# Masked two-precision 3x3 convolution: bands of 8, 8, 4 and 8 row pairs, images prepared two ahead, scales first in the queue

## What was changed

The bands become 8, 8, 4 and 8 row pairs (448, 448, 224 and 448 columns). `rounded` and `mask` get two buffers each. While image n is multiplied, ScalarE rounds image n + 2 and spreads the masks of image n + 1 at the start of the body, and VectorE pools and chooses image n + 2; clipping, masking, row sums and differences are still those of image n + 1, now in one instruction for each precision instead of two (the first image keeps its two parts, now 3 and 4 rows of blocks). For the fast band the scaling of the low products is split in two (inner pair of banks, outer pair). Both activation scales come as one tensor, first in SyncE's queue, instead of two broadcast loads from ScalarE's. In the first image band 0's high products precede band 1's low products.

```diff
-    BANDS = 4
-    T_ROWS = PAIRS // BANDS
-    N = T_ROWS * W
+    BAND = ((0, 8), (8, 8), (16, 4), (20, 8))
+    BANDS = len(BAND)
+    N_MAX = 8 * W
-    CUT = (0, 4, BY)
+    CUT = (0, 3, BY)
-        rounded = {k: sb(f"rounded_{k}", [P, HW], I16) for k in "hl"}
+        rounded = {k: [sb(f"rounded_{k}{p}", [P, HW], I16) for p in range(2)] for k in "hl"}
-        mask = {k: sb(f"mask_{k}", [P, BY, W], F16) for k in "hl"}
+        mask = {k: [sb(f"mask_{k}{p}", [P, BY, W], F16) for p in range(2)] for k in "hl"}
...
         @block.sync
+            sp.dma_start(act_scales_sb[:, :], scales).then_inc(s_scales, 16)
             sp.dma_start(wraw["l"][:, :, :], w_low).then_inc(s_w["l"], 16)
...
             def step(i, p, load=True):
                 store(i, p, 0)
                 if load:
-                    load_after(i + p, 1 - p)
+                    load_after(i + 1, p)
                 store(i, p, 1)
...
         @block.scalar
+                if ahead > 0:
+                    masks(n + 1, 1 - p)
+                if ahead > 1:
+                    quantise("l", i + 1, p, 0)
+                low_scaled(n, 0)
+                if ahead > 1:
+                    quantise("l", i + 1, p, 1)
                 low_scaled(n, 1)
                 shared_tile(n, 0)
-                if after:
-                    quantise("h", *ahead, 0)
+                if ahead > 1:
+                    quantise("h", i + 1, p, 0)
                 shared_tile(n, 1)
-                if after:
-                    quantise("h", *ahead, 1)
+                if ahead > 1:
+                    quantise("h", i + 1, p, 1)
                 low_scaled(n, 2)
-                if after:
-                    act.wait_ge(s_chosen, n + 3)
-                    masks(n + 1, 0, BY)
                 low_scaled(n, 3)
                 shared_tile(n, 2)
                 shared_tile(n, 3)
...
         @block.vector
+                if ahead > 0:
+                    clip("l", m, mp)
+                    clip("h", m, mp)
+                    apply_mask("l", m, mp)
+                    apply_mask("h", m, mp)
+                    row_sums("l", m, mp)
+                if not early(n):
+                    dve.wait_ge(s_stored[p], 32 * i)
+                out_rows(n, p, 0)
+                if ahead > 0:
+                    row_sums("h", m, mp)
                 out_row(n, p, 1, 0)
+                if ahead > 0:
+                    differences("l", m, mp, 3)
                 out_row(n, p, 1, 1)
+                if ahead > 0:
+                    differences("h", m, mp, 3)
+                if ahead > 1:
+                    pool_blocks(i + 1, p)
+                    choose(n + 2)
+                out_rows(n, p, 2)
+                out_rows(n, p, 3)
```

More of the change, by code:

```diff
@@ L17, with conv_program @@
 BITS = {"h": (8, 8), "l": (4, 4)}
-def conv_program(nc, x, w_high, w_low, scale_high, scale_low, y):
+def conv_program(nc, x, w_high, w_low, scales, y):
     B, C, H, W = x.shape
@@ L40, in conv_program @@
     PAIRS = H // 2
-    BANDS = 4
-    T_ROWS = PAIRS // BANDS
-    N = T_ROWS * W
-    assert N <= 512
+    BAND = ((0, 8), (8, 8), (16, 4), (20, 8))
+    BANDS = len(BAND)
+    N_MAX = 8 * W
+    assert N_MAX <= 512 and sum(count for _, count in BAND) == PAIRS
     SUMS = PAIRS * PITCH + 2
-    CUT = (0, 4, BY)
+    CUT = (0, 3, BY)
     PART = [(CUT[q], CUT[q + 1]) for q in range(2)]
@@ L100, in conv_program @@
         warm = sb("warm", [P, 1], F16)
-        act_scale = {k: sb(f"act_scale_{k}", [P, 1], F32) for k in "hl"}
+        act_scales_sb = sb("act_scales", [P, 2], F32)
+        act_scale = {k: act_scales_sb[:, j:j + 1] for j, k in enumerate("lh")}
         inv_act = {k: sb(f"inv_act_{k}", [P, 1], F32) for k in "hl"}
@@ L164, in moving, with columns, fast_index, prepared @@
         def moving(k, p, band, row, dx):
+            t0, count = BAND[band]
             if row == "d1-d2":
-                return rows(inner[k][band][p], 1 + dx, INNER_PITCH, T_ROWS)
+                return rows(inner[k][band][p], 1 + dx, INNER_PITCH, count)
             if row in ("d0-d2", "d1-d3"):
-                return rows(outer[k][band][p], (row == "d1-d3") * PITCH + 1 + dx, 2 * PITCH, T_ROWS)
+                return rows(outer[k][band][p], (row == "d1-d3") * PITCH + 1 + dx, 2 * PITCH, count)
             if row is None:
-                return rows(rowsum[k][p], band * T_ROWS * PITCH + 1 + dx, PITCH, T_ROWS)
-            return rows(plane[k][p], (2 * band * T_ROWS + row) * PITCH + 1 + dx, 2 * PITCH, T_ROWS)
+                return rows(rowsum[k][p], t0 * PITCH + 1 + dx, PITCH, count)
+            return rows(plane[k][p], (2 * t0 + row) * PITCH + 1 + dx, 2 * PITCH, count)
+        def columns(band):
+            return BAND[band][1] * W
+        def fast_index(n, band):
+            return len(FAST) * (n - 1) + FAST.index(band)
+        def prepared(n, q=1):
+            return n + 1 + q
         def first_image(n):
@@ L182, in over_images @@
         def over_images(eng, body):
-            body(0, 0, True)
-            body(0, 1, True)
+            body(0, 0, 2)
+            body(0, 1, 2)
             with eng.Fori(1, B // 2 - 1) as i:
[L186 to L189, removed]
+                body(i, 0, 2)
+                body(i, 1, 2)
+            body(B // 2 - 1, 0, 1)
+            body(B // 2 - 1, 1, 0)
         TURN_BANKS = {"l": (3, 7, 3), "h": (4, 5, 3)}
@@ L247, in _ @@
                 step(i, 1)
[L248 to L251, removed]
+            for i in range(B // 2 - 2, B // 2):
+                step(i, 0, load=False)
+                step(i, 1, load=False)
             sp.wait_ge(s_stored[0], 32 * (B // 2))
@@ L312, in products @@
             def products(k, p, band, tile):
-                out = psum[:, BANK[band % 2][tile], 0:N]
+                out = psum[:, BANK[band % 2][tile], 0:columns(band)]
                 parts = [(row, mat + dx, dx) for row, mat in PRODUCTS[tile] for dx in range(3)]
@@ L320, in products, with wait_prepared @@
                 return last
+            def wait_prepared(signal, n, band):
+                if first_image(n):
+                    pe.wait_ge(signal, 1 if band == 0 else 2)
+                elif band == 0:
+                    pe.wait_ge(signal, prepared(n))
             def low(n, p, band):
@@ L324, in low @@
                 new = not (first_image(n) and band < 2)
+                wait_prepared(s_rowsum["l"], n, band)
+                if new:
+                    pe.wait_ge(s_shared, g - 1)
                 if fast(n, band):
@@ L336, in low @@
                     products("l", p, band, "M3").then_inc(s_low, 1)
[L337 to L349, removed]
+                else:
+                    products("l", p, band, "T")
+                    if new:
+                        pe.wait_ge(s_out, 2 * g - 3)
+                    products("l", p, band, "A")
+                    if new:
+                        pe.wait_ge(s_out, 2 * g - 2)
+                    products("l", p, band, "B").then_inc(s_low, 1)
             def high(n, p, band):
                 g = BANDS * n + band
-                if band % 2 == 0:
-                    pe.wait_ge(s_rowsum["h"], 2 * n + band // 2 + 1)
-                pe.wait_ge(s_scaled, g + 1)
+                wait_prepared(s_rowsum["h"], n, band)
                 if fast(n, band):
@@ L358, in high @@
                         pe.wait_ge(s_wT["h"], 3)
-                    pe.wait_ge(s_diff["h"], 2 * (len(FAST) * (n - 1) + FAST.index(band) + 1))
+                    pe.wait_ge(s_diff["h"], 2 * fast_index(n, band) + 2)
+                    pe.wait_ge(s_scaled_inner, fast_index(n, band) + 1)
                     products("h", p, band, "M1").then_inc(s_high, 1)
                     products("h", p, band, "M2")
+                    pe.wait_ge(s_scaled, g + 1)
                     products("h", p, band, "M0").then_inc(s_high, 1)
                     products("h", p, band, "M3").then_inc(s_high, 1)
-                    return
-                for tile in "TAB":
-                    products("h", p, band, tile).then_inc(s_high, 1)
+                else:
+                    pe.wait_ge(s_scaled, g + 1)
+                    for tile in "TAB":
+                        products("h", p, band, tile).then_inc(s_high, 1)
             pe.wait_ge(s_wq["l"], 3)
@@ L384, in body @@
                         sum_weights("h")
+                        high(n, p, 0)
                         low(n, p, 1)
+                        high(n, p, 1)
                     else:
@@ L403, in elements @@
         def elements(q):
+            if q is None:
+                return slice(0, HW)
             return slice(PART[q][0] * POOL * W, PART[q][1] * POOL * W)
@@ L413, in quantise @@
                 if first_image(n):
+                    part = elements(q)
                     if q == 0:
@@ L444, in _, with scale_banks @@
             quantise("h", 0, 0, 0)
[L445 to L449, removed]
+            masks(0, 0, 0)
+            for m in range(2):
```

(197 more changed lines are left out.)

121 lines of the change are left out of this document (56 added, 65 removed).

## What the kernel has to compute

```python
def _predictor_mask(x):                      # 8x8 blocks, per channel
    pooled = x.reshape(B, C, H // 8, 8, W // 8, 8).mean(axis=(3, 5))
    m = pooled >= 0.05
    return repeat(repeat(m, 8, axis=2), 8, axis=3)

x_high = where(mask, x, 1e-5)
x_low  = where(mask, 1e-5, x)
y = conv3x3(quant_act_uint(x_high, 0.02, 8 bits), quant_weight_per_oc(w_high, 8 bits)) \
  + conv3x3(quant_act_uint(x_low,  0.04, 4 bits), quant_weight_per_oc(w_low,  4 bits))
# x: 32 x 128 x 56 x 56 float32, w: 128 x 128 x 3 x 3, padding 1, stride 1
```

## The kernel as it stood

| | |
|---|---|
| median of three runs | 711.26 us |
| the profiled execution: its time, its span | 710.8 us, 709.0 us |
| TensorE (PE) busy | 649.0 us, 92% |
| VectorE (DVE) busy | 593.7 us, 84% |
| ScalarE (ACT) busy | 469.7 us, 66% |
| granted TensorE clock, mean | 0.997 |
| DMA, mean over the span | 147 GB/s |
| chain that ended last | PE 67%, DVE 26%, issue 3% |

### Its profile

One profiled execution on the slowest core, in us unless ns is written; L12 is line 12 of the kernel. 1 busy time (PEld: TensorE's weight loads), 2 busy tenths in 40 slices (PEclk: granted clock), 3 DMA queues, 4 the chain that ended last, 5 costly groups with the idle time before them and its releaser, 6 DMA issues.

```text
span 709.0 us, 11076 instructions
## 1 busy us (share of the span) xinstructions
PE 649.0 (92%) x3714; PEld 350.3 (49%) x3714; DVE 593.7 (84%) x956; ACT 469.7 (66%) x460; POOL 10.0 (1%) x30
## 2 busy tenths in 40 slices
PE   0699999999999999999999999999999999999996
PEld 0355554555555555545555554555555555555553
DVE  4987899888889888889888889888889988888963
ACT  3768667667667666766666766766766766766742
POOL 2300000000000000000000000000000000000000
PEclk9999999999999999999999999999999999999999
DMA  6234324434324434423444422443432443432122
GB/s 248 92 136 183 122 118 170 181 136 181 142 114 153 181 136 181 156 115 136 181 153 164 175 113 120 181 171 146 181 121 111 176 181 136 181 141 114 63 91 92
DMA packets 14553, 104.07 MB, mean 147 GB/s; under 512 B 1872, under 2 KB 1872, under 8 KB 10576
## 3 DMA queue, kind: packets, MB, share of 16 engines
q1 hardware_dynamic: 14256, 103.95, 38.5%
q10 hardware_dynamic: 288, 0.00, 0.0%
HBM read 52.56 MB, written 51.38 MB: 147 GB/s over the span
## 4 chain that ended last, share of the span: by engine, by line
PE 67%; DVE 26%; issue 3%; DMA 1%; ACT 1%; DVEq 1%; ACTq 0%
PE psum L317 67%; DVE plane_h L593 7%; DVE ybuf L656 5%; DVE ybuf L645 3%; DVE rowsum_h L611 2%; DVE upper L639 2%; DVE outer_l L623 2%; DVE inner_l L628 1%; DMA act_scale_h<-act_scale_high 1%; DVE pooled L566 1%; DVE rowsum_l L611 1%; DVE lower L639 0%; ACT wT_h L437 0%; ACT wT_l L437 0%; DVEq L592 0%
## 5 line engine op out<-in xcount | busy, mean ns | idle before, releaser
L462 ACT ACTIVATE psum<-psum,ratio 128x1176 f32<-128x1176 f32 (+1 forms) x128 | 165.4, 1292 | 179.5 <-PE psum L317 179.3
L317 PE MATMUL psum<-plane_l,wT_l 128*128 128x392 f16 x1164 | 219.6, 337 | 32.0 <-DVE ybuf L645 20.5
L317 PE MATMUL psum<-plane_h,wT_h 128*128 128x392 f16 x1164 | 219.5, 337 | 0.0
L317 PEld LDWEIGHTS psum<-plane_l,wT_l 128*128 128x128 f16 x1164 | 107.2, 96 | 138.5 <-DVE ybuf L645 32.4
L317 PEld LDWEIGHTS psum<-plane_h,wT_h 128*128 128x128 f16 x1164 | 112.2, 96 | 91.1 <-issue 1.6
L593 DVE TENSOR_TENSOR plane_l<-clipped_l,mask_l 128x1792 f16<-128x1792 f16 x64 | 62.3, 974 | 84.0 <-ACT mask_l L429 81.1
L656 DVE SCALAR_TENSOR_TENSOR ybuf<-psum,out_scale_h,shared 128x392 f32<-128x392 f32 x194 | 112.2, 618 | 10.1 <-ACT shared L469 8.7
L566 DVE TENSOR_REDUCE pooled<-xbuf 128x28 f32<-128x1792 f32 x64 | 111.2, 1777 | 0.0
L469 ACT ACTIVATE shared<-psum,bias,out_scale_h 128x392 f32<-128x392 f32 x128 | 86.2, 674 | 32.7 <-PE psum L317 32.7
L422 ACT ACTIVATE rounded_l<-xbuf,inv_act_l 128x1792 int16<-128x1792 f32 x64 | 101.9, 1592 | 7.7 <-DVE neg_q_eps_h L517 7.7
L422 ACT ACTIVATE rounded_h<-xbuf,inv_act_h 128x1792 int16<-128x1792 f32 x64 | 102.4, 1600 | 0.0
(11 more groups left out here) (78 smaller groups left out, 311.8 us busy)
## 6 DMA issues: line engine op xcount, KB each, us to landing
y<-ybuf SPq DMA_DIRECT2D x64, 784.0 KB, 3.3
xbuf<-x SPq DMA_DIRECT2D x31, 1568.0 KB, 7.6
xbuf<-x SPq DMA_DIRECT2D x1, 896.0 KB, 7.9
xbuf<-x SPq DMA_DIRECT2D x1, 672.0 KB, 10.1
wraw_l<-w_low SPq DMA_DIRECT2D x1, 576.0 KB, 5.7
wraw_h<-w_high SPq DMA_DIRECT2D x1, 576.0 KB, 8.9
act_scale_l<-act_scale_low ACTq DMA_DIRECT2D x1, 0.5 KB, 5.9
act_scale_h<-act_scale_high ACTq DMA_DIRECT2D x1, 0.5 KB, 8.2
```

The costliest lines, as they stand in the source:

```text
L317: last = nc.tensor.matmul(out, wT[k][:, mat, :], moving(k, p, band, row, dx), start=(k == "l" and j == 0), stop=(j == len(parts) - 1), ski ...
L462: nc.scalar.activation(banks, banks, ACT.Identity, scale=ratio[:, 0:1]).then_inc(s_scaled, 1)
```

## A guess before measuring

TensorE was taken to become the bound at 19.7 to 19.9 us an image, gaining 1.2 to 1.4 us over some 31 images, 37 to 43 us, with the start's gain taken back: 671 us, between 663 and 686.

## On the chip

Run time went down by 6.9%.

The changed kernel takes 662.34 us (median of 4 runs, 662.12 to 662.75) against 711.04 us for the kernel before (710.68 to 713.17): ratio 0.931, 95% interval 0.9291 to 0.9329. The profiled execution spans 660.5 us against 709.0.

The account below looks back on a forecast made before the run.

Parts of the forecast that it names:

- TensorE becomes the bound: Steady part: with early masks VectorE needs some 18.5 us an image, so TensorE, 20.0 us an image before, sets the time.
- The stalls, and 0.15 us at most for the refill after them: Steady part: TensorE's waits for VectorE to empty PSUM (10.3 us per 200) go, and pipeline refills, at most 0.15 us an image.
- The columns, 0.15 us an image: TensorE's columns per image fall from 44,688 to 44,352 with the new bands, 0.75% or 0.15 us.
- The start gains 1 to 2 us from the scales, and pooling image 2 within image 0 takes that back: Start: scales, awaited 9.37 us by VectorE, come first and gain 1 to 2 us; pooling image 2 (3.47 us) cancels it.
- VectorE's long stretch ahead of the first output rows could make it slower: Slower case, chance 0.04: PSUM emptying falls behind TensorE, giving 21.9 us an image, 735 us in all.
- The mask is late because pooling and choosing lie in the image that needs it, and because ScalarE makes it between two scalings: Steady part: claimed cause of VectorE's 24.0 us mask wait per 200 us; preparing one image earlier should have the mask ready.

## Afterwards

### Why the prediction was right in its main mechanism and wrong in two terms of its sum

The main cause, stated outright: the mask reached VectorE too late, and the change makes it early. Before, VectorE stood 24.0 us of every 200 waiting for ScalarE's mask; that put the emptying of PSUM behind TensorE and cost 1.40 us an image. After, neither wait is left, and TensorE is busy 200.00 us of 200. With the masks alone made late again, and all else of the change kept, the kernel took 713.54 us, about as slow as before, with VectorE waiting 3.2 us an image for the mask. With bands of 7 row pairs again and the masks early, it took 667.74 us.

- **TensorE becomes the bound.** Right. VectorE has 18.2 us of work in an image of 19.57 us (18.5 was forecast), and its remaining waits are for TensorE.
- **The stalls, and 0.15 us at most for the refill after them.** This is the first term that was too small, and the forecast gave no row for it; no run shows a refill as such, but more stall than the idle times say. The forecast took TensorE's 189.67 busy us in 200 as its work, 20.0 us an image. But the busy time holds part of the stalls: the two were written as 0.39 and 0.69 us idle and lengthened the distance between matmuls by 0.55 and 0.85. So 0.32 us of each image's busy time was stall, not 0.15, and the work was 19.7 us (21.11 - 1.40). The forecast gave 19.7 to 19.9 us an image after; it is 19.57. The saving is 1.54 us, not 1.2 to 1.4, and it comes 30 times, not 31: 46.2 us where 37 to 43 were forecast.
- **The columns, 0.15 us an image.** Right, a little less: 19.69 us with bands of 7 and 19.57 with the new ones, both without stalls, 0.12 us an image. Put into the kernel before alone, the bands took 697.79 us, because there they also shorten the late mask's stall, from 1.40 to 1.00 us an image. The two parts overlap; the gains of each alone may not be added.
- **The start gains 1 to 2 us from the scales, and pooling image 2 within image 0 takes that back.** Both halves missed, and this is the second term: nothing was forecast, and image 1 began 2.3 us earlier (48.10 against 50.41). The scales first are worth more: with the two broadcast loads put back, VectorE's first instruction went from 2.52 to 9.08 us, TensorE's first matmul from 9.20 to 14.41, image 1's first matmul from 48.10 to 55.69, and the kernel took 669.88 us. Of these 7.6 us, 5.2 are the later first matmul, and 2.4 are matmuls of image 0 at the lower clock (granted 0.88 from 20 to 30 us, against 1.00). And what took part of the gain back is not the pooling of image 2 in the main but the order of VectorE's steps before it. TensorE's first matmul came 5.5 us earlier than before the change (9.20 against 14.69), image 1 only 2.3. The sums that make the fast band's weights now stand behind both clips of image 1 and band 1's rows; TensorE waits 4.16 us for them in image 0 (0.48 before), and then works at the lower clock for a while (granted 0.59 from 36.69 to 40.85 us). With these sums moved ahead of the clips alone, and the pooling left where it is, image 1 began 4.4 us earlier and the kernel took 658.36 us. With both terms the gain was 48.5 us of span (46.2 + 2.3), where 37 to 43 were forecast.
- **VectorE's long stretch ahead of the first output rows could make it slower.** Did not happen with early masks: band 0's rows are written from 310.82 us, and their next user, the second product of band 2, starts at 314.72. That the danger was real is shown by the kernel with the masks made late: there the same rows came at 315.53, behind band 2's first product (314.86), and TensorE waited 0.95 us for them.
- **The mask is late because pooling and choosing lie in the image that needs it, and because ScalarE makes it between two scalings.** The trace of the kernel before bears out the second reason and not the first:

```profile
312.06 0.19 DVE L577 TENSOR_SCALAR chosen<-pooled 128x49 f16<-128x49 f32 x1 [0.20 <-DVE pooled L566]
...
316.87 1.22 ACT L462 ACTIVATE psum<-psum,ratio 128x1176 f32<-128x1176 f32 x1 [2.43 <-PE psum L317]
318.01 0.61 ACT L429 ACTIVATE mask_l<-chosen,one 128x392 f16<-128x392 f16 x1
```

The choice was there at 312.25 us, and the mask was begun at 318.01, behind a scaling of band 2 for which ScalarE stood idle 2.43 us, from 314.44. Made in that idle time, the mask would by estimate have been there at 315.05 (314.44 + 0.61), before VectorE asked for it at 316.07 (318.74 - 2.67). So moving the mask up in ScalarE's order may have been enough; no run makes the masks early with the old pooling and single buffers, and so their share in the gain is not shown.

The scales' part begins with the DMA issues. The page's rows of before, then of after (KB each, us from issue to landing):

```profile
act_scale_l<-act_scale_low ACTq DMA_DIRECT2D x1, 0.5 KB, 5.9
act_scale_h<-act_scale_high ACTq DMA_DIRECT2D x1, 0.5 KB, 8.2
```

```profile
act_scales<-scales SPq DMA_DIRECT2D x1, 1.0 KB, 1.8
```

Half a KB took 8.2 us from a queue of its own, while the weights and the image of the other queue were moving; 1 KB ahead of them took 1.8. In the Trainium skill, "DMA: Bandwidth & Descriptors" says under "Issuing engines are not separate DMA queues" that transfers issued by different engines run on the same DMA engines and interleave. The trace agrees: the first scale was issued at 0.74 us, as were the low weights, and the second at 1.18 us; the weights took 5.7 us and the scales 5.9 and 8.2 us, so the second queue did not bring them past the weights. How much of the 8.2 us is the broadcast itself and how much the company was not separated.

### What to carry to other kernels

When two engines are both short of full and each waits for the other, look for the third one whose late result starts the round, and at what that one stood behind in its own order; here a mask that takes 0.6 us to make, moved to where VectorE waited 3.2 us for it, cost 51 us. Cost a stall by the distance between the same two instructions with and without it, not by the idle time written beside it. And put a small load that everything hangs on first in the queue, then follow the chain behind it to the next wait, for part of what it brings may stop there.

### What the runs showed of the hardware that was not expected

- A matmul of 448 columns takes 198 ns: the fifteen of a band took 2.97 us (305.53 - 302.56 in the changed kernel), against 186.7 ns for 448 columns at 2.4 GHz, with the granted clock at 1.00. At 392 columns it is 173 ns (2.59 us for fifteen), at 224 columns 100 ns (1.50 us): about 6 to 7% over the columns at each width. In the Trainium skill, "TensorE: Matmul & The Clock Gate" gives, under "Wait — 56ns, not 53.3ns?", the columns over the clock and about 2.5 ns for back-to-back matmuls. By that an image's 114 matmuls would be estimated at 18.8 us (44,352 columns / 2.4 GHz + 114 x 2.5 ns); the trace has 19.57, and the measurement decides.
- Behind the 4.16 us without a matmul in image 0 of the changed kernel TensorE worked for a while at the lower of its two clocks, 1.2 GHz: three matmuls of 448 columns took 1.12 us (40.65 - 39.53), 373 ns each, at a granted clock of 0.50, before the 198 ns at 2.4 GHz returned. The granted clock from 36.69 to 43.00 us is 0.73. Stalls of 0.4 to 1.0 us an image left the granted clock at 1.00.
